# Output product, norms and features moved into attention's second half and the feed-forward loops

### What does this kernel compute?

```python
x = x + ln(attn0(ln(x)))   # 16 heads of 16, full attention, LoRA weights, biases
x = x + ln(ffn0(ln(x)))    # 2 rounds: top-6 gate softmax, 6 experts + 2 shared, silu, biases, residual
x = x + ln(attn1(ln(x)))   # 16 query heads on 4 key heads, rotary, causal
x = x + ln(ffn1(ln(x)))    # 8 experts of width 512; softmax router, weights kept up to a total of 0.9
# ffn1, for each expert e:
#   out += (silu(h @ gate_w[e].T) * (h @ up_w[e].T)) @ down_w[e].T * w[:, e]
# both attentions end in  y @ Wo  (attn0 with LoRA and a bias)
```

### What was edited?

A class `Tail` takes the place of `out_projection` and the norms behind each attention. Rows 0 to 511, whose attention is done after half of the units, get their output product, both norms and their features between steps of the second half of the units: the products and the turns take slots of the scores' ring, the scaling and the addition to x go to GpSimd. Rows 512 to 1023 get theirs inside the first turns of the feed-forward loop that follows. The router of the second feed-forward works on halves of the rows, once ahead of the loop and once inside it, and the first four blocks of that loop go in the order expert 0, expert 1 (rows 0 to 511), expert 0, expert 1 (the others). Buffers are laid out anew for it. Cut to its core:

```diff
+    class Tail:   # k: 0, 1 first attention's halves, 2, 3 the second's
+        RING = [(0, "turn", 0), (2, "product", 0), (3, "product", 1), (18, "features", 0)]
+        def tensor_turn(self, pe, k, bank):       # 8 transposes of attn, to two banks
+        def turned_hi / turned_lo                 # ScalarE, VectorE: high and low parts of the turned rows
+        def tensor_product(self, pe, k, i, bank): # two of four row tiles, into one bank
+        def keep_product(self, act, k, i, bank):  # ScalarE, PSUM to work_h[k]
+        def moments(self, dve, k, second):        # 4 bn_stats, 4 bn_aggr
+        def add(self, pool, k):
+            self.power(pool, k, 0)
+            for i in range(4):
+                pool.tensor_scalar(work_h[k][:, i, :], work_h[k][:, i, :], mv[:, i, 0:1], rstd[:, i:i + 1],
+                                   ALU.subtract, ALU.mult).then_inc(self.scaled, 1)
+            for i in range(4):
+                ...
+                pool.tensor_tensor(x_res[:, t, :], x_res[:, t, :], work_h[k][:, i, :], ALU.add).then_inc(self.x, 1)
+        def normal(self, pool, k):                # power again, and 4 tensor_scalar on GpSimd
+        def tensor_features / feature_hi / feature_lo / keep_feature
...
     def attention(...):
+        side_at = tstart[PAIRS] + pv_lag + 4
+        ring += [(side_at + at, 3, kind, i) for at, kind, i in tail.RING]
         ring.sort()
...
     Ffn0, TensorE:
+            tail0.tensor_turn(pe, 1, 5)
             pe.wait_ge(s_wf, F0_SPLIT)
             for k in range(NK0 + ULAG):
+                if k == 1:
+                    for i in range(2):
+                        tail0.tensor_product(pe, 1, i, 5 + i)
+                if k == TURN + 1:                 # TURN = 7
+                    pe.wait_ge(Tail.flo, 3)
+                    pe.wait_ge(Tail.keep, 3)
+                    tail0.tensor_features(pe, 1, 1, 7)
...
+                if k == TURN:
+                    pe.wait_ge(s_wbe, E0)
+                    tail0.tensor_features(pe, 1, 0, 7)
     Ffn0, GpSimd:
+                if k == 2:
+                    tail0.add(pool, 1)
+                if k == 3:
+                    tail0.normal(pool, 1)
...
+    order = [(0, 0), (1, 0), (0, 1), (1, 1)] + [(e, hf) for e in range(2, E1) for hf in range(2)]
...
     Ffn1, TensorE:
+            Router.logits(pe, 0, 1)
+            tail1.tensor_turn(pe, 3, 2)
             for k in range(NK1 + DLAG):
-                if HEAD <= k < NK1:
+                if k < NK1:
                     gate_up(pe, k)
+                if k == 0:
+                    for i in range(2):
+                        tail1.tensor_product(pe, 3, i, 2 + i)
+                    Router.rows(pe, 0, 0)
+                if k == 1:
+                    pe.wait_ge(Tail.kept_out, 8)
+                    for e in range(E1):
+                        Router.spread(pe, 0, e)   # two banks, emptied by ScalarE and VectorE in turn
+                if k == FEAT1:                    # 4
+                    ...
+                        tail1.tensor_features(pe, 3, c, 2 + c)
+                if k == GATE1:                    # 5
+                    ...
+                    Router.logits(pe, 1, 2)
+                if k == ROWS1:                    # 7
+                    Router.rows(pe, 1, 3)
+                    for e in range(E1):
+                        Router.spread(pe, 1, e)
     Ffn1, VectorE:
+            Router.weights(dve, 0, 1)             # the chain of 17 steps, on half of the rows
+            for c in range(NC):
+                tail1.turned_lo(dve, 3, c, 2 + c)
             for k in range(NK1):
+                if k == 0:
+                    for e in range(1, E1, 2):
+                        Router.keep_spread_dve(dve, 0, e)
+                    tail1.moments(dve, 3, 0)
+                if k == 2:
+                    tail1.moments(dve, 3, 1)
...
+                if k == GATE1:
+                    Router.weights(dve, 1, 2)
...
     Ffn1, GpSimd:
+                if k == 2:
+                    tail1.add(pool, 3)
                     load_expert(pool, 2)
+                if k == 3:
+                    tail1.normal(pool, 3)
```

More of the change, by code:

```diff
@@ L80, in build @@
     xlo = sb("xlo", [P, NC, T], F32R, A_ + 16 * K)
-    pt = sb("pt", [P, 4, 2, HALF], F32, A_ + 8 * K)
+    pt0 = [sb(f"pt0_{i}", [P, 2, HALF], F32, G_ + 4 * K * i) for i in range(4)]
+    pt1 = [sb(f"pt1_{i}", [P, 2, HALF], F32, at) for i, at in enumerate((76 * K, 80 * K, 84 * K, 100 * K))]
     q0_t = sb("q0_t", [P, PAIRS, T], F32R, C_)
@@ L142, in build @@
     wg_sb = small("wg_sb", [P, ROUNDS, NC, 8], F32)
-    res_t = sb("res_t", [P, NC, T], F32, C_)
+    res_h = [sb(f"res_h{hf}", [P, NC, HALF], F32, at) for hf, at in enumerate((G_ + 18 * K, C_))]
     xc_t = sb("xc_t", [P, NC, T], F32, C_ + 8 * K)
@@ L624, in build, with attention @@
     stages.append(Project0)
-    def attention(tag, causal, q_t, k_t, operands, loads, v_ready, extra_pool, lead, rows_off, pv_lag):
+    def attention(tag, causal, q_t, k_t, va, pt, o_t, operands, loads, v_ready, extra_pool, lead, rows_off, pv_lag, tail, chain):
         shared = k_t.shape[1] == 2
@@ L658, in attention @@
         ring += [(out_at[u], 0, "out", u) for u in range(NU)]
+        side_at = tstart[PAIRS] + pv_lag + 4
+        ring += [(side_at + at, 3, kind, i) for at, kind, i in tail.RING]
         ring.sort()
+        side_slot = {(kind, i): 2 * (n % 2) for n, (_, _, kind, i) in enumerate(ring)}
         s_s = sem(tag + "_scores")
@@ L725, in gpsimd @@
                             extra_pool(pool, v)
+                    tail.gpsimd(pool, chain, s - side_at)
             @staticmethod
@@ L735, in slot_free @@
                             pe.wait_ge(s_nmE, i + 1)
+                        elif kind == "out":
+                            pe.wait_ge(s_at, i + 1)
                         else:
-                            pe.wait_ge(s_at, i + 1)
+                            tail.wait_slot(pe, chain, kind, i)
                 def scores(n, i):
@@ L813, in tensor @@
                             max_rows(n, i)
-                        else:
-                            out_tiles(n, i)
+                        elif kind == "out":
+                            out_tiles(n, i)
+                        else:
+                            slot_free(n)
+                            if kind == "turn":
+                                pe.wait_ge(s_at, PAIRS)
+                            tail.tensor(pe, chain, kind, i, 2 * (n % 2))
                         n += 1
@@ L847, in scalar @@
                             act.activation(o_t[:, v % 2, :], PS[:, 7, 0:256], ACT.Copy).then_inc(s_oE, 1)
+                    tail.scalar(act, chain, s - side_at, side_slot)
             @staticmethod
@@ L862, in normalise @@
                        .then_inc(s_at, 1)
[L864 to L879, removed]
@@ L880, in attention @@
-        return Att
[L884 to L925, removed]
@@ new lines, in maximum @@
+                def maximum(n, i):
+                    u, qt, kh, w = tiles[i]
+                    dve.wait_ge(s_s, i + 1)
+                    if (i == 0 or tiles[i - 1][0] != u) and u >= 4:
+                        dve.wait_ge(s_neg, u - 3)
+                    dve.tensor_reduce(mx[:, u % 4, qt:qt + 5:4, kh], PS[:, 2 * (n % 2):2 * (n % 2) + 2, 0:w],
+                                      AX.X, ALU.max).then_inc(s_max, 1)
+                    if i + 1 == send[u]:
+                        dve.wait_ge(s_max, i + 1)
+                        if u >= 2:
+                            dve.wait_ge(s_nm, 2 * (u - 1))
+                        dve.tensor_reduce(nmd[:, u % 2, :], mx[:, u % 4, :, 0:n_kh[u]], AX.X, ALU.max, negate=True)\
+                            .then_inc(s_neg, 1)
@@ new lines, in vector @@
+                n = 0
+                for s in range(-len(tiles), NS + 6):
+                    while n < len(ring) and ring[n][0] <= s:
+                        _, _, kind, i = ring[n]
+                        if kind == "scores":
+                            maximum(n, i)
+                        elif kind == "out":
+                            normalise(n, i)
+                        elif kind != "rows":
+                            tail.evacuate(dve, chain, kind, i, 2 * (n % 2))
+                        n += 1
+                    tail.vector(dve, chain, s - side_at)
@@ L972, in build @@
     F0_SPLIT = 20
-    att0 = attention("att0", False, q0_t, k0_t, operands0, loads0, lambda pe: pe.wait_ge(s_vaug0, NT), split_f0, 9, 3, 2)
+    tail0 = Tail(turned_hl, lambda pe: pe.wait_ge(s_wlo, 4), bo_st, res_h)
+    att0 = attention("att0", False, q0_t, k0_t, vaug, pt0, o_t0, operands0, loads0, lambda pe: pe.wait_ge(s_vaug0, NT),
+                     split_f0, 9, 3, 2, tail0, 0)
     stages.append(att0)
[L975 to L979, removed]
     def stands_before(dve, step, logit, gt, eq, n):
@@ L1057, in spread_slot @@
         return rows_slot(q) + (e + 1) // 2
+    TURN = 7
     def sum_slot(k):
```

(154 more changed lines are left out.)

285 lines of the change are left out of this document (210 added, 75 removed).

### What did one profiled run look like?

The page is one execution under the profiler, slowest core; times in us unless marked ns, Lnnn a source line. Parts: engine busy times, 40 slices in busy tenths (PEclk is TensorE's granted clock), DMA queues, the critical chain, the costliest instruction groups (busy, mean ns, idle before and its releaser), DMA issues.

```text
span 945.6 us, 13826 instructions
## 1 busy us (share of the span) xinstructions
PE 834.8 (88%) x5048; PEld 536.8 (57%) x5048; DVE 587.3 (62%) x892; ACT 466.8 (49%) x904; POOL 366.7 (39%) x452
## 2 busy tenths in 40 slices
PE   6758999999868999985689999985999999999994
PEld 4523333333356777764533443345788888888883
DVE  6577879998165777766365777626655444544444
ACT  3216768888746456443124567754424333333423
POOL 4111112440035562534433454413235556555622
PEclk9959989999979999996756999996999999999998
DMA  7695542200001100000792200000110111010001
GB/s 235 141 193 93 110 73 66 69 2 1 2 0 51 42 2 1 0 1 0 222 168 69 69 1 2 2 2 1 67 68 1 67 67 32 36 67 1 1 1 44
DMA packets 22183, 49.01 MB, mean 52 GB/s; under 512 B 5252, under 2 KB 9540, under 8 KB 20836
## 3 DMA queue, kind: packets, MB, share of 16 engines
q0 software_dynamic: 11040, 31.27, 13.3%
q1 hardware_dynamic: 10932, 16.79, 6.8%
q10 hardware_dynamic: 144, 0.07, 0.0%
HBM read 36.58 MB, written 13.63 MB: 53 GB/s over the span
## 4 chain that ended last, share of the span: by engine, by line
PE 68%; DVE 12%; ACT 7%; DMA 5%; issue 4%; POOL 3%; SPq 0%; ACTq 0%; DVEq 0%; POOLq 0%
PE PS L519 37%; PE PS L797 10%; PE PS L779 8%; PE PS L748 5%; DVE mx L872 4%; DMA q_t<-scr_q 4%; ACT pt L838 3%; DVE stats L319 1%; PE PS L753 1%; PE PS L767 1%; DVE f_g L1285 1%; DVE h_lo L1296 1%; POOL rstd L333 1%; ACT g_hi L1193 1%; PE PS L423 1%
## 5 line engine op out<-in xcount | busy, mean ns | idle before, releaser
L872 DVE TENSOR_REDUCE mx<-PS 128x2 f32<-128x1024 f32 (+1 forms) x224 | 246.7, 1110 | 58.3 <-PE PS L748 28.2
L838 ACT ACTIVATE pt<-PS 128x512 f32<-128x512 f32 x448 | 222.9, 549 | 96.9 <-PE PS L779 96.8
L1769 DVE TENSOR_TENSOR m_glo<-m_g,m_ghi 128x512 fp32r<-128x512 f32 x64 | 82.6, 1290 | 127.7 <-ACT m_ghi L1749 127.7
L797 PE MATMUL PS<-pt,vaug 128*32 128x256 f32 (+1 forms) x1664 | 144.0, 395 | 1.7 <-ACT o_t L847 0.9
L1785 POOL TENSOR_TENSOR m_sw<-m_s,wb 128x512 f32<-128x512 f32 x64 | 82.7, 1292 | 138.0 <-ACT m_s L1615 112.3
L748 PE MATMUL PS<-k_t,q_t 64*128 64x512 f32 (+1 forms) x448 | 101.7, 450 | 31.3 <-DMA q_t<-scr_q 22.3
L1615 ACT ACTIVATE m_s<-PS 128x512 f32<-128x512 f32 x64 | 38.3, 598 | 165.7 <-PE PS L519 165.7
L779 PE MATMUL PS<-q_t,k_t 64*128 64x512 f32 x448 | 110.7, 490 | 6.7 <-ACT pt L838 6.0
L779 PEld LDWEIGHTS PS<-q_t,k_t 64*128 64x128 f32 x448 | 44.1, 191 | 103.1 <-ACT pt L838 86.3
L519 PE MATMUL PS<-xhi,w_hi 128*128 128x512 f32 x256 | 100.6, 393 | 0.0
L519 PE MATMUL PS<-xhi,w_lo 128*128 128x512 f32 x256 | 100.3, 392 | 0.0
(11 more groups left out here) (238 smaller groups left out, 1433.1 us busy)
## 6 DMA issues: line engine op xcount, KB each, us to landing
stage<-in_w_f POOLq DMA_DIRECT2D x7, 1536.0 KB, 6.9
k_t<-scr_k POOLq DMA_DIRECT2D x6, 512.0 KB, 5.8
stage<-in_w_f POOLq DMA_DIRECT2D x6, 512.0 KB, 3.8
k_t<-scr_k POOLq DMA_DIRECT2D x8, 256.0 KB, 5.3
scr_k<-parts SPq DMA_DIRECT2D x8, 256.0 KB, 3.4
q_t<-scr_q POOLq DMA_DIRECT2D x8, 256.0 KB, 7.5
q_t<-scr_q POOLq DMA_DIRECT2D x4, 512.0 KB, 6.4
q_t<-scr_q POOLq DMA_DIRECT2D x2, 1024.0 KB, 11.0
```

The lines of the kernel that those rows point to most:

```text
L797: m = pe.matmul(PS[32 * j:32 * j + 32, 7, lo - 256 * half:256], vaug[:, kt, w:w + 32], pt[:, s % 4, par, lo:hi], start=kt == 0, stop=s + 1 ...
L838: act.activation(pt[:, s % 4, par, q0:HALF], PS[:, 4 + (2 * s + par) % 3, q0:HALF], ACT.Exp, scale=0.25).then_inc(s_e, 1)
L872: dve.tensor_reduce(mx[:, u % 4, qt:qt + 5:4, kh], PS[:, 2 * (n % 2):2 * (n % 2) + 2, 0:w], AX.X, ALU.max).then_inc(s_max, 1)
L1769: dve.tensor_tensor(m_glo[:, k % 3, :], m_g[:, k % 2, :], m_ghi[:, k % 3, :].bitcast(F32), ALU.subtract)\
```

### What were the times without the change?

| | us |
|---|---|
| median of 3 runs (lowest, highest) | 948.11 (945.87, 948.79) |
| the profiled execution's own time / its span | 947.39 / 945.6 |
| TensorE busy in the span | 834.8 (88%) |
| VectorE busy | 587.3 (62%) |
| ScalarE busy | 466.8 (49%) |
| GpSimd busy | 366.7 (39%) |
| first attention ends (its last normalisation of the output) | 255.8 |
| second attention ends | 631.1 |

### What did the forecast say?

The prediction took TensorE to bound the kernel except at the two seams. About 23 us of filled waits, less 13 us given back in attention and the loops, left a gain of 10 us: 938 us, 80% range 925 to 948.

### Faster or slower?

Change in run time: +3.8%.

The changed kernel takes 981.45 us (979.44 to 982.36), the one before in the same comparisons 946.99 us: a ratio of 1.0385, with a 95% interval of 1.0352 to 1.0418. It is slower by about 35 us.

What follows compares the result with a forecast made beforehand.

Steps and rivals of the forecast that it cites:

- In each attention 3 us each: Both attentions: ring slots held longer and some 6 us more VectorE work would cost 3 us in each.
- a part of 2 us at the start of the first loop: Start of the first feed-forward loop: GpSimd's adds and the features' evacuation would together cost 2 us.
- The halves of the work that go into attention cost there what they save at the seam: Both attentions: TensorE is full, so moved work costs there what it saves at the seam; no net gain.
- something to win, at the router: Router's stage, 23 us at mean clock 0.75: the clock no longer falls, saving up to 5.8 us.
- About 23 us in all: Filled norm waits: 9.0 us in first seam, 8.6 in second, up to 5.8 from the router's clock.
- The other side, as told: VectorE paces both second halves: 8 us lost in each, 10 at loops' starts; 951 us; slower by over 0.3%: 0.13.
- The prediction's first premise: TensorE bounds both attentions and both feed-forward loops, standing still only at the two seams, each 22.5 us long.

### Why was the prediction wrong?

**The main cause.** The change handed GpSimd the scaling and the additions of the norms, and they stand as blocks of some 9 and 6 us in its fixed order, ahead of small operations that TensorE waits for: the causal masks, the split of the maxima, the weighting of the experts' activations. Two runs show it from either side. With that load alone added to the kernel before, on data that nothing reads, it took 967.08 us instead of 943.15. With GpSimd taken out of the moved work (its powers left out, the wide operations done by VectorE on 8 of 256 columns) the changed kernel fell from 981.45 to 944.65 us, against 944.40 for the kernel before. It is the block and not the amount: the same 14 operations added to each attention of the kernel before one at a time, four steps apart, gave 944.71 us against 944.40. In the profiles GpSimd's share is 15.5 of the 41.8 us that the second halves of the two attentions lost, and 15.4 us in the two feed-forward loops; the other 26.3 us of attention's loss stay without it.

**"In each attention 3 us each": the step that failed.** The prediction's sum priced attention by the held slots of the scores' ring and by VectorE, the two that looked full. It gave GpSimd a part of 2 us at the start of the first loop and, without a reason, nothing in attention; GpSimd was busy for 39% of the span. The measured cost inside attention is 16.0 and 25.8 us. Leaving the wide operations out but for 8 columns, in attention alone, gave 18.5 us back, 14.6 of them in the second halves of the two attentions. The operations are not small either: 1.21 us for each scaling of 128x256 on GpSimd, four in a row 4.85 us, against 1.93 us for four on ScalarE in the norms before. The Trainium skill, "GPSIMD Engine Reference", section 4.1, sends elementwise work to VectorE, calls two-input work about 2 times slower on GpSimd and one-input work roughly line-rate. The addition roughly agrees, 0.73 us against 0.42 on VectorE; the scaling, with one wide input and two column operands, does not: 1.21 against 0.41.

**"The halves of the work that go into attention cost there what they save at the seam": too low with the 3 us on top.** The seams are the stretches between each attention and the loop behind it. The first seam before held 1.97 us of TensorE's turns, 6.9 of products and 3.7 of features; half of that, some 6 us, is an estimate of what moved into each attention. With 3 us on top that is some 9 us, but without any GpSimd in the moved work the last eight of the 16 units still took 11.7 us more than before in the first attention and 14.6 in the second. In the second attention 7.0 of the 14.6 us are a unit without moved work of note that ran at a mean clock of 0.62; a wait of 0.80 us of the turn into features for its slot and one of 1.34 us for the slot that the features held came ahead of it. The sum had no term for a lower clock in attention; the prediction had the clock only as something to win, at the router. What made it fall stays open: in the changed kernel waits of 1.2 and 1.3 us at the same two steps of the first attention were followed by a unit at 1.00. The Trainium skill, "TensorE: Matmul & The Clock Gate", part 1, says that half rate is the default and that activity releases the full one. The trace agrees with the two levels: a step of the products with the values takes 1.08 us at half and 0.64 at full clock.

**"About 23 us in all" of waits filled at the seams: right in place, not in yield.** The gaps closed, the first up product following the turn within 0.85 us instead of 22.5 us. In the changed kernel the two loops with their seams gave back only 2.0 and 1.3 us, because the chain of norm, features and weights had moved inside the loop and TensorE met it there: a wait of 11.0 us for the first gate's weights (2.4 before), since VectorE stood in the moments until GpSimd had added, and GpSimd came to that only behind 6.53 us of the gate's powers. Without GpSimd in the moved work the two stretches gave back 8.1 and 10.6 us, 18.7 in all; a wait of 5.1 us for the gate's weights was left. Some 12 of the 18.7 us are, by the estimate above, TensorE's own work that attention does now; that leaves some 7 us of filled waits where the sum had 23.

**The other side, as told, was right in direction and not in mechanism.** The prediction's strongest way to the other side had VectorE setting the pace, at 951 us. With scaling and adding on VectorE and nothing left out the kernel took 956.39 us, and there VectorE was indeed busy for 16.94 of 18.6 us in one unit of the first attention. But with that work on GpSimd it takes 25 us more than this.

**What this leaves.** Freed of GpSimd, and with the wide operations all but left out, the change wins and loses the same: 944.65 us against 944.40. With all of them on VectorE it still loses, 956.39 us against 943.15. How the 11.7 us of the first attention divide between moved work, slots, VectorE (busy for 14.72 of 15.3 us in one of its units) and clock was not tried separately, nor was the changed kernel with GpSimd's operations one by one. The prediction's first premise, that TensorE stands still only at the two seams, does not hold either: on the page before it waits 22.3 us for the transfers of the queries, which come back from memory outside SBUF, and 22.4 us after.

### What carries over to other kernels?

An engine that is busy 40% of the time can still be the one that must not be blocked: before handing it work, look in its own timeline at what stands next in its queue, and whether a full engine waits for that. Put such work in single operations between the urgent ones: 14 operations in each attention, on spare data in the kernel before, cost 23.9 us in two blocks, and nothing measurable when spread. A wait that is filled at a seam of dependent steps is gained only if the steps' results are not needed soon after it. And look at TensorE's clock behind new waits in a stretch that it filled: one unit here lost 7.0 us at a mean clock of 0.62, while another behind similar waits kept the full clock.

### What did the runs show of the hardware that was not expected?

- GpSimd takes longer for a scaling with one wide input and two column operands (1.21 us for 128x256) than for an addition of two wide inputs (0.73 us). Even on 8 columns four scalings take 1.56 us, 0.39 us each.
- With no GpSimd in the moved work, waits of 0.80 and 1.34 us, 4.7 us apart, inside a full stretch of the second attention were followed by a unit at a mean granted clock of 0.62, 7.0 us longer than before. Waits of 1.2 and 1.3 us, 4.6 us apart, in the first attention of the changed kernel were followed by one at 1.00. What tells the two apart is open.
- One GpSimd operation of 0.72 to 1.24 us at every fourth step of attention, between masks on which TensorE waits, shows no cost: 944.71 against 944.40 us.
